# Both narrow attentions with two heads on row halves, stacks loaded ahead, three PSUM banks in turn

## The chip, the cores and the metric

The kernel runs on one core of one Trainium2 chip. The metric is the device time of one execution in microseconds (us). The kernel before took 1265.03 us, the median of three runs between 1259.82 and 1267.17.

## The reference, cut to what matters

The program is a two-layer gated network over x of 2 x 512 x 256 with a context of 2 x 1024 x 256. The change touches only the two attentions of the first layer's first half. Each has 2 batches x 16 heads = 32 pairs of batch and head, with 512 queries; the first has 1,024 keys (the context), the second 512 (x itself).

```python
x = x + tanh(g_xattn[0]) * _L0_xattn_ref(_layernorm(x), ctx_1024, mask, ...)

def _L0_xattn_ref(input_tensor, ctx_tensor, ctx_attn_mask, ...):   # H = 16 heads, D = 256
    ca = _mha(input_tensor, ctx_tensor, ctx_attn_mask, cq_w, cq_b, ck_w, ck_b, cv_w, cv_b)
    x = _self_output(ca, input_tensor, co_w, co_b, co_g, co_be)
    sa = _mha(x, x, None, sq_w, sq_b, sk_w, sk_b, sv_w, sv_b)
    x = _self_output(sa, x, so_w, so_b, so_g, so_be)
    ...

def _mha(x, ctx, mask, ...):
    q, k, v = split_heads(x @ qw + qb), split_heads(ctx @ kw + kb), split_heads(ctx @ vw + vb)
    scores = einsum('bqhd,bkhd->bhqk', q, k) / sqrt(16)
    if mask is not None: scores = scores + mask
    return einsum('bhqk,bkhd->bqhd', softmax(scores, axis=-1), v)
```

The heads are 16 wide, hence "narrow". What follows (an FFN with 4-bit weights, a second cross attention with heads of 64, a mixture of experts) is the same in both kernels.

## The kernel before

The stages: the prologue (layernorm, projections of q, k and v, stores of q and k) runs to about 59 us, the first attention (1,024 keys, with a mask) to 288, its output projection and the projections of the second to 337, the second attention (512 keys, no mask) to 477. Each stage is a block: one function for each engine, and a barrier that all engines reach before the next block begins.

**One round** handles two heads of 512 queries; there are 16 rounds in each attention (32 pairs). A round has `tiles` steps, one for each 128 keys: 8 in the first attention, 4 in the second. Each head's q and k stand in SBUF as a *stack* of 48 rows (16 features, three parts of an fp16 split), and one matmul over the stack gives q times k. Four stacks are held in turn (`bufs` = 4).

Each pair of scores is computed twice. First come **candidates** (queries on the output's rows, L1335 in `paired_attention`, L983 in `narrow_attention`), which VectorE reduces to the maximum of each query (L1466, L1101). The maxima of a round are turned into a row by TensorE (L1425, L1057), copied by ScalarE and loaded by DMA as the **shift row** (L1537, L1168) below the q stack, so that the **scores** (keys on the output's rows, L1344, L1000) come out with the maximum already subtracted. ScalarE takes their exponential (L1440, L1072) into `probs`, the **weighted** product with v runs on TensorE (L1367, L1027) for two steps at a time, and once a round ScalarE draws the result (`drawn`) to SBUF, TensorE turns it (`turned`, L1412, L1044) and VectorE divides it (L1120). Candidates run `lead` = tiles + 9 steps ahead of the weighted product, scores two steps ahead.

**The two forms.** `paired_attention` (first attention) has the two heads on row halves: head 0 in rows 0 to 48, head 1 in rows 64 to 112, each matmul contracting 49 or 50 rows. Its step on TensorE is candidates of head 0, scores of head 1, half of a weighted product (256 of the 512 queries), candidates of head 1, scores of head 0. `narrow_attention` (second attention) has both heads in all rows (97 and 99 contracted, k filled with zeros where the other head stands) and needs three loads for a stack, where the paired form needs four, or six with the mask row. Its step is both scores, candidates of head 0, at every other step the whole weighted product, candidates of head 1.

**PSUM banks.** Banks 0 to 3 hold scores, bank 6 the weighted product. Candidates of head 0 use bank 4, those of head 1 bank 5. Bank 7 is shared by the turned heads and the maxima row. Each use waits until the one before it in its bank was read.

**SP**, whose queue issues all the loads in order, first fills four stacks (for the first attention from L1515, L1518, L1522), two values, the parameters, then runs once a round: wait for the row of maxima and load the shift row into the next stack (L1537, L1168); wait for the round's last scores and load the stack four rounds on (L1145, L1149); wait for the weighted product and load the values two rounds on (L1528, L1159). In the kernel before, the block of the attention begins with fills of ones or zeros in q and k; the stack loads wait for these.

Of the kernel before, what the change touches and what calls it, by code (L numbers as in the profile page):

```python
# [20 lines left out]
P = 128  # L21
# [578 lines left out]
class Prologue:  # L600
# [256 lines left out]
    def build(self, loads, mask_store, raw_loads):  # L857
        m = self.m
        self.others = len(loads[-1])
        with m.block() as block:  # L860
            @block.sync
            def _(sp):
                self.load(sp, *loads)
                for dst, source in raw_loads:
                    sp.dma_start(dst, source).then_inc(m.raw_loaded.sem, 16)

                sp.wait_ge(m.finished.sem, m.finished.at(1))
                mask_store(sp)
                self.run.store(sp)

                sp.wait_ge(m.stored.sem, m.stored.at(16 * B + self.run.transfers()))

# [34 lines left out]
def narrow_attention(m, ident, fold, q_scr, k_scr, values, result, n_keys, mask_rows=None, mask_bias=None,  # L907
                     preload=(), aside=None):
# [26 lines left out]
    bufs = 4  # L935
    body = bufs * tiles
    lead = tiles + 9
    lag = lead // tiles
    masked = mask_rows is not None
    loads = 3 + 2 * masked  # L940
    stack = 3 * HEAD_W
    mask_at = 2 * stack
    shift_at = mask_at + 1
    all_rows = shift_at + 2
    start = 3
    loops = (units - start - lead) // body
    with ExitStack() as mem:
# [3 lines left out]
        q_buf = sb("q_buf", [P, bufs, NQ], F16)  # L951
        k_buf = sb("k_buf", [P, bufs, 2, n_keys], F16)
        ones = sb("ones", [1, n_keys], F16)
# [11 lines left out]
        def candidate_bank(h):  # L965
            return m.psum[:, 4 + h, :]

        turned = m.psum[:, 7, 0:QT * 64]
        row_view = m.psum[0:2 * QT, 7, QT * 64:QT * 64 + P]
# [5 lines left out]
        def candidates(pe, base, v, h):  # L975

            if has(base, v):
                r, j = divmod(v, tiles)
                t, c = divmod(j, halves)
                if not isinstance(base, int) or base + v >= 1:  # L980

                    pe.wait_ge(m.maxed.sem, m.maxed.at(base * 2 + (2 * v + h - 1)))
                pe.matmul(candidate_bank(h), q_buf[0:shift_at, r % bufs, t * P:(t + 1) * P],  # L983
                          k_buf[0:shift_at, r % bufs, h, c * BANK:(c + 1) * BANK],
                          start=True, stop=True).then_inc(m.candidates.sem, 1)


        def pe_step(pe, base, base_round, k):
            u = k + 2
            if has(base, u):  # L990
                r, j = divmod(u, tiles)
                if j == 0:

                    pe.wait_ge(m.shift_loaded[r % 2].sem,
                               m.shift_loaded[r % 2].at(0) + (base_round // 2 + (r // 2 + 1)) * 32)
                if not isinstance(base, int) or base + u >= 2:

                    pe.wait_ge(m.probs.sem, m.probs.at(base + (u - 1)))
                for h in range(2):
                    ins = pe.matmul(score_banks(u)[:, h, :],  # L1000
                                    k_buf[0:all_rows, r % bufs, h, j * P:(j + 1) * P],
                                    q_buf[0:all_rows, r % bufs, :], start=True, stop=True)
                ins.then_inc(m.scores.sem, 1)
            v = k + lead
            if has(base, v) and v % tiles == 0:

                r = v // tiles
                signal = m.stack_loaded[r % bufs]
                pe.wait_ge(signal.sem,
                           signal.at(0) + (base_round // bufs + (r // bufs + 1)) * (16 * loads))  # L1010

            candidates(pe, base, v, 0)
            if k % 2 == 1 and has(base, k):
                r, j = divmod(k, tiles)
                if j == 1:

                    pe.wait_ge(m.values_loaded[r % 2].sem,
                               m.values_loaded[r % 2].at(0) + (base_round // 2 + (r // 2 + 1)) * 16)
                    if not isinstance(base, int) or base_round + r >= 1:

                        pe.wait_ge(m.drawn.sem, m.drawn.at(base_round + r))

                pe.wait_ge(m.probs.sem, m.probs.at(base + (k + 1)))
                for odd in range(2):
                    for h in range(2):
                        at = 64 * odd + 32 * h
                        ins = pe.matmul(m.psum[at:at + V_COLS, 6, :], v_buf[:, r % 2, h, j - 1 + odd, :],  # L1027
                                        probs[:, (k - 1 + odd) % 4, h, :], start=j == 1,
                                        stop=j == tiles - 1)
                ins.then_inc(m.weighted.sem, 2)  # L1030
            candidates(pe, base, v, 1)
            if k % tiles == 1 and has(base, k - tiles):

# [228 lines left out]

# [1941 lines left out]
```

## Time and profile before

| | |
|---|---|
| median of three runs | 1265.03 us (1259.82 to 1267.17) |
| the profiled execution | 1261.74 us, its span 1260.0 |
| mean granted TensorE clock | 0.919 |
| TensorE busy | 1078.8 us (86%) |
| VectorE busy | 863.3 (69%) |
| ScalarE busy | 620.0 (49%) |
| GpSimd busy | 484.8 (38%) |

The stages, by the busy time of each engine in windows of the span:

| stage | us | TensorE | VectorE | ScalarE | clock |
|---|---|---|---|---|---|
| prologue, 0 to 58.9 | 58.9 | 36.0 | 37.2 | 22.7 | 0.97 |
| first attention, 58.9 to 288 | 229.1 | 205.1 | 180.8 | 154.1 | 0.93 |
| projections, 288 to 337 | 49.0 | 35.4 | 32.6 | 14.5 | 0.72 |
| second attention, 337 to 477 | 140.0 | 126.3 | 94.0 | 75.2 | 0.91 |
| the rest, to 1260 | 783.0 | 676.1 | 518.6 | 353.5 | 0.93 |

PE is TensorE, DVE VectorE, ACT ScalarE, POOL GpSimd, and SP the engine that issues DMAs; SPq is its queue of instructions. In a row "L1335 MATMUL psum<-k_buf,q_buf 49*128 49x512 f16" the line of the kernel comes first, then output and inputs, then the tile's shape. "[0.39 <-PE psum L1344]" is the idle time ahead of an instruction and what ended it. A clock of 1.00 is full speed (2.4 GHz), 0.50 is half. Matmuls of one row half overlap with those of the other in these rows, so it is their starts that tell the pace.

### The profile page before, as it was taken

The page shows a single profiled execution, that of the slowest core. Times are in us where ns is not written, and L with a number is a line of the kernel's source. Part 1 is how long each engine was busy: PE and PEld are TensorE (multiplying, and loading weights), DVE is VectorE, ACT ScalarE, POOL GpSimd, SP SyncE. Part 2 cuts the span into 40 slices and gives each one's busy share as a digit, 9 for nine tenths or more (in the row PEclk, how much of TensorE's full clock was granted, in tenths as well). Part 3 has the DMA queues.
Part 4 walks back from the last instruction along what each step waited for, and adds up shares of the span by engine and source line. Part 5 has one row for each costly group of instructions (what it writes and reads, how often), then busy time and mean ns, then how long its engine had stood idle before and what let it go on. Part 6 is the DMA issues. An engine that isn't in the chain of part 4 may idle for free. (4 is left out here: it accounts for less than half of the span.)

```text
span 1260.0 us, 24199 instructions
## 1 busy us (share of the span) xinstructions
PE 1078.8 (86%) x8434; PEld 618.6 (49%) x8434; DVE 863.3 (69%) x1612; ACT 620.0 (49%) x945; POOL 484.8 (38%) x432
## 2 busy tenths in 40 slices
PE   4779999996789996874648989999878999999995
PEld 2413333333323334362435457777755666666664
DVE  4788888837577746677646579999867455544442
ACT  4217877783145674415442468888732244422221
POOL 4179999000284000104550038885002144444432
PEclk9959999996779997886878999999979999999998
DMA  6361111100521110000000525554010244422222
GB/s 217 135 180 38 55 36 54 36 18 1 159 85 47 42 30 1 1 1 1 1 1 31 186 60 172 165 161 126 9 34 14 72 96 113 91 45 39 44 39 59
DMA packets 55871, 84.75 MB, mean 67 GB/s; under 512 B 10256, under 2 KB 37904, under 8 KB 55504
## 3 DMA queue, kind: packets, MB, share of 16 engines
q1 hardware_dynamic: 43280, 54.36, 13.7%
q0 software_dynamic: 12496, 29.10, 9.9%
q8 instruction: 63, 1.03, 0.3%
q14 instruction: 32, 0.26, 0.1%
HBM read 55.40 MB, written 22.71 MB: 62 GB/s over the span
## 5 line engine op out<-in xcount | busy, mean ns | idle before, releaser
L1466 DVE TENSOR_REDUCE part_max<-psum 128x1 f32<-128x512 f32 x256 | 165.2, 686 | 15.9 <-PE psum L1335 13.4
L1440 ACT ACTIVATE probs<-psum,mask_bias 128x1024 f32<-128x1024 f32 x128 | 141.4, 1113 | 47.0 <-PE psum L1344 44.7
L1335 PE MATMUL psum<-k_buf,q_buf 49*128 49x512 f16 x256 | 102.8, 419 | 21.6 <-DMA k_buf<-mask_scr 9.9
L2586 POOL DMA_INDIRECT sums_dram<-weighted_rows,rows_of x39 | 61.8, 1586 | 153.2 <-DVE weighted_rows L2797 143.1
L1101 DVE TENSOR_REDUCE neg_max<-psum 128x1 f32<-128x512 f32 x128 | 84.3, 688 | 26.3 <-PE psum L983 22.5
L1344 PE MATMUL psum<-q_buf,k_buf 50*128 50x512 f16 x256 | 97.2, 393 | 1.3 <-ACT probs L1440 1.2
L2722 ACT ACTIVATE hidden_hi<-psum 128x640 f16<-128x640 f32 x47 | 33.1, 704 | 119.5 <-PE psum L2640 119.5
L2784 DVE TENSOR_TENSOR prod<-psum,silu 128x682 f32<-128x682 f32 x47 | 40.8, 868 | 65.8 <-ACT silu L2740 65.8
L189 PE MATMUL psum<-experts,slot_x_hi 128*128 x234 | 83.1, 355 | 2.1 <-issue 1.9
L1737 ACT ACTIVATE xt_hi<-psum 128x512 f16<-128x512 f32 x128 | 70.3, 595 | 29.1 <-PE psum L1699 28.9
L1367 PE MATMUL psum<-probs,v_buf 128*32 128x256 f32 x1024 | 82.5, 395 | 1.0 <-ACT probs L1440 0.6
L190 PE MATMUL psum<-experts,slot_x_hi 128*128 x234 | 83.0, 355 | 0.0
L191 PE MATMUL psum<-experts,slot_x_lo 128*128 x234 | 82.9, 354 | 0.0
L1745 DVE SCALAR_TENSOR_TENSOR xt_lo<-psum,xt_hi 128x512 f16<-128x512 f32 x128 | 81.8, 680 | 1.1 <-ACT xt_hi L1737 1.1
L1752 DVE TENSOR_REDUCE neg_max<-psum 128x1 f32<-128x1024 f32 x64 | 78.1, 1222 | 4.6 <-PE psum L1687 2.6
L1335 PEld LDWEIGHTS psum<-k_buf,q_buf 49*128 49x128 f16 x256 | 23.7, 94 | 109.2 <-DVE part_max L1466 87.8
L2740 ACT ACTIVATE silu<-psum 128x682 f32<-128x682 f32 x47 | 34.8, 740 | 84.0 <-PE psum L191 83.9
L1072 ACT ACTIVATE probs<-psum 128x1024 f32<-128x1024 f32 x64 | 61.9, 1015 | 22.0 <-PE psum L1000 22.0
L1727 ACT ACTIVATE ffn_weights<-psum,neg_max 128x1024 f32<-128x1024 f32 x64 | 71.4, 1116 | 1.1 <-DVE neg_max L1752 1.1
L189 PE MATMUL psum<-experts,hidden_hi 128*128 (+1 forms) x235 | 64.9, 276 | 6.9 <-DVE hidden_tails L2769 6.9
L2766 DVE TENSOR_TENSOR hidden_lo<-psum,hidden_hi 128x640 f16<-128x640 f32 x47 | 38.7, 824 | 46.5 <-ACT hidden_tails L2724 46.5
L1699 PE MATMUL psum<-ident,ffn_weights 128*128 128x128 f32 x512 | 68.5, 275 | 2.0 <-DVE xt_lo L1745 0.9
(458 smaller groups left out, 2980.6 us busy)
## 6 DMA issues: line engine op xcount, KB each, us to landing
z<-in_moe POOLq DMA_DIRECT2D x18, 512.0 KB, 4.1
z<-in_moe SPq DMA_DIRECT2D x9, 512.0 KB, 3.5
k_scr<-k_t_hi SPq DMA_DIRECT2D x16, 256.0 KB
v_buf<-values SPq DMA_DIRECT2D x16, 256.0 KB, 2.4
k_buf<-k_scr SPq DMA_DIRECT2D x32, 128.0 KB, 2.9
k_scr<-k_t_lo SPq DMA_DIRECT2D x12, 256.0 KB
k_buf<-k_scr SPq DMA_DIRECT2D x32, 96.0 KB
z<-in_moe POOLq DMA_DIRECT2D x6, 468.0 KB, 3.8
```

What stands on the lines that cost most here:

```text
L189: pe.matmul(out, w_hi, x_hi, start=first, stop=False)
L190: pe.matmul(out, w_hi, x_lo, start=False, stop=False)
L191: return pe.matmul(out, w_lo, x_hi, start=False, stop=last)
L1101: dve.tensor_reduce(neg_max[:, r % 2, h, t:t + 1], candidate_bank(h), AX.X, ALU.max, negate=True).then_inc(m.maxed.sem, 1)
L1335: pe.matmul(candidate_bank(h), q_buf[rows, r % bufs, t * P:(t + 1) * P], k_buf[rows, r % bufs, c * BANK:(c + 1) * BANK], start=True, stop= ...
L1344: ins = pe.matmul(score_banks(u)[:, h, :], k_buf[rows, r % bufs, j * P:(j + 1) * P], q_buf[rows, r % bufs, :], start=True, stop=True)
L1367: ins = pe.matmul(m.psum[at:at + V_COLS, 6, cols], v_buf[:, r % 2, h, j - 1 + odd, :], probs[:, (k - 1 + odd) % 4, h, cols], start=j == 1 ...
L1440: act.activation(probs[:, u % 4, :, :], score_banks(u), ACT.Exp, bias=bias, scale=scale).then_inc(m.probs.sem, 1)
L1466: dve.tensor_reduce(part_max[:, r % 2, h, t, c:c + 1], candidate_bank(h), AX.X, ALU.max).then_inc(m.maxed.sem, 1)
L1727: act.activation(probs[:, u % 2, :], m.psum[:, (u % 2) * 2:(u % 2) * 2 + halves, :] .rearrange("p h q -> p (h q)"), ACT.Exp, bias=neg_max[ ...
L1745: dve.scalar_tensor_tensor(pt_lo[:, u % 2, h * 4:(h + 1) * 4, :], turn_bank(u, h).rearrange("p (j q) -> p j q", q=P), PROBS_FACTOR, pt_hi[ ...
L1752: dve.tensor_reduce(neg_max[:, u % 4:u % 4 + 1], m.psum[:, (u % 2) * 2:(u % 2) * 2 + halves, :], AX.XY, ALU.max, negate=True).then_inc(m.m ...
```

## The change

Both attentions now run in `paired_attention`; `narrow_attention` is deleted.

1. `BankRing`: banks 4, 5 and 7 are used in turn by everything that used 4, 5 or 7: candidates, turned heads, maxima row. With 8 tiles a round has 16 + 2 = 18 uses, a multiple of three. With 4 tiles it has 8 + 2 = 10, and two spare uses, which nobody makes, are counted after step 2 to bring it to 12. Each use waits for the reader of the last real use of its bank.
2. `PairedStacks`: the q and k stacks live outside the attention block. Their rows of ones are filled once (for the first attention VectorE fills k and GpSimd fills q at the head of the prologue; for the second GpSimd fills both in the block of the projections), and the first four stacks are loaded by SP at the end of the block ahead, after the stores of q and k have landed: 4 x 6 loads for the first attention, 4 x 4 for the second.
3. The second attention has the step and the row halves of the paired form, weighted products of 256 columns, and four loads for a stack. Its own fills and its row of ones go.
4. `start`, the number of steps written out ahead of the loop, is 4 where it was 3; the second attention's loop makes two trips instead of three, and more steps are written out behind it.

```diff
@@ class Prologue
                 sp.wait_ge(m.stored.sem, m.stored.at(16 * B + self.run.transfers()))
+                stacks.load_first(sp)
...
             def _(dve):
+                stacks.set_key_rows(dve)
                 self.on_vector(dve)
...
             def _(pool):
+                stacks.set_query_rows(pool)
                 self.on_pool(pool)
@@ 
+class BankRing:
+    banks = (4, 5, 7)
+
+    def __init__(self, tiles, lead):
+        self.tiles, self.lead = tiles, lead
+        self.spare = -(2 * tiles + 2) % len(self.banks)
+        self.per_round = 2 * tiles + 2 + self.spare
+
+    def uses(self, k):
+        j = k % self.tiles
+        return [("candidates", 0), ("candidates", 1)] + [("turned", 0)] * (j == 1) + \
+            [("row", 0)] * ((k + self.lead) % self.tiles == 1) + [("spare", 0)] * (self.spare * (j == 2))
...
+class PairedStacks:
+    def __init__(self, m, sb, q_scr, k_scr, n_keys, mask_rows=None):
+        self.q = sb("q_stacks", [P, self.bufs, NQ], F16)
+        self.k = sb("k_stacks", [P, self.bufs, n_keys], F16)
+        self.loads = 4 if mask_rows is None else 6
...
+    def set_key_rows(self, dve):
+        for at in (32, 96):
+            dve.memset(self.k[at:at + 32, :, :], 1.0).then_inc(self.m.constants.sem, 1)
...
+    def load_first(self, sp):
+        sp.wait_ge(self.m.constants.sem, self.m.constants.at(4))
+        for r in range(self.bufs):
+            self.load(sp, r, r)
@@ paired_attention
-    start = 3
+    start = 4
...
-        turned = m.psum[:, 7, 0:QT * 64]
-        row_view = m.psum[0:2 * QT, 7, QT * 64:QT * 64 + P]
+        def candidate_bank(v, h):
+            return m.psum[:, ring.bank(v - lead, ("candidates", h)), :]
...
@@ the second projection
                 def set_ones(pool):
                     pool.memset(values1[:, :, :, HEAD_W:], 1.0).then_inc(m.rows_set.sem, 1)
+                    pool.wait_ge(m.rows_set.sem, m.rows_set.at(1))
+                    stacks.set_query_rows(pool)
+                    stacks.set_key_rows(pool)
...
-                            NarrowValuesJob(wv, x_views, values1, TT, co["sv_b"][:, :], ones_set)], set_ones)
+                            NarrowValuesJob(wv, x_views, values1, TT, co["sv_b"][:, :], ones_set)], set_ones, stacks.load_first)
...
-                narrow_attention(m, ident[:, :], fold[:, :], q0_scr, k1_scr, values1, result, NQ,
+                paired_attention(m, ident[:, :], fold[:, :], stacks, values1, result, NQ,
                                  preload=so_loads + f_loads, aside=split_and_add)
```

TensorE in the loop of the second attention, before: three steps from the middle of a round, with the scores (L1000) ahead of the candidates (L983) and the weighted product (L1027) in whole rows of 512.

```order
L983 MATMUL psum<-k_buf,q_buf 128x512 [waits maxed]
L998 REGISTER_ALU
L1000 MATMUL psum<-q_buf,k_buf 128x512 [waits probs]
L1000 MATMUL psum<-q_buf,k_buf 128x512
L982 REGISTER_ALU [waits stack_loaded_1]
L983 MATMUL psum<-k_buf,q_buf 128x512 [waits maxed]
L1027 MATMUL psum<-probs,v_buf 32x512 [waits probs]
L1027 MATMUL psum<-probs,v_buf 32x512 x3
L982 REGISTER_ALU
L983 MATMUL psum<-k_buf,q_buf 128x512 [waits maxed]
```

The same place in the changed kernel.

```order
L1073 MATMUL psum<-k_stacks,q_stacks 128x512 [waits maxed]
L1082 MATMUL psum<-q_stacks,k_stacks 128x512
L1118 ISA
L1053 REGISTER_ALU [waits stack_loaded_1]
L1073 MATMUL psum<-k_stacks,q_stacks 128x512 [waits maxed]
L1130 REGISTER_ALU
L1082 MATMUL psum<-q_stacks,k_stacks 128x512 [waits probs]
L1105 MATMUL psum<-probs,v_buf 32x256 [waits probs]
L1105 MATMUL psum<-probs,v_buf 32x256 x3
```

The first candidates (L1073) and with them the wait for the new stack now stand ahead of the step's scores (L1082), and candidates and scores alternate.

SP in one round of the second attention, before: shift row, stack (three loads), values.

```order
L1168 DMA q_buf<-shift_row 1x4x128 [waits row_copied]
L1168 DMA q_buf<-shift_row 1x4x128
L1193 REGISTER_ALU
L1145 ISA [waits scores]
L1145 DMA q_buf<-q_scr 96x512
L1149 DMA k_buf<-k_scr 48x512
L1149 ISA
L1149 DMA k_buf<-k_scr 48x512
L1159 ISA [waits weighted]
L1159 DMA v_buf<-values_1 128x256
```

And in the changed kernel.

```order
L1244 DMA q_stacks<-shift_row 1x4x128 [waits row_copied]
L1244 DMA q_stacks<-shift_row 1x4x128
L1259 REGISTER_ALU
L971 ISA [waits scores]
L971 DMA q_stacks<-q_scr 48x512
L973 DMA k_stacks<-k_scr 48x512
L971 ISA
L971 DMA q_stacks<-q_scr 48x512
L973 DMA k_stacks<-k_scr 48x512
L1235 ISA [waits weighted]
L1235 DMA v_buf<-values_1 128x256
```

The order of the three kinds is the same; the stack has one load more.

SP at the end of the prologue's block, before: the block ends behind the last stores, and the first stack load follows the barrier.

```order
L440 DMA k_scr<-k_t_hi 128x1024
L440 DMA k_scr<-k_t_lo 128x1024
L860 UNCONDITIONAL_BRANCH [waits stored]
L1541 UNCONDITIONAL_BRANCH [waits barrier_Pool_Activation_PE_DVE_SP_release]
L1515 DMA q_buf<-q_scr 48x512 [waits ready,rows_set]
L1518 DMA k_buf<-k_scr 48x1024
L1522 DMA k_buf<-mask_scr 1x1024
```

In the changed kernel.

```order
L440 DMA k_scr<-k_t_hi 128x1024
L440 DMA k_scr<-k_t_lo 128x1024
L971 DMA q_stacks<-q_scr 48x512 [waits constants,stored]
L973 DMA k_stacks<-k_scr 48x1024
L976 DMA k_stacks<-mask_scr 1x1024
L971 DMA q_stacks<-q_scr 48x512
```

The 24 loads of four stacks now stand ahead of the block's end, and only the barrier and the loads of values follow.

## Rows read from the trace of the kernel before

**Rows 1.** Timeline, TensorE, first attention: start us, us, engine, line, operation, out<-in.

```profile
123.48 0.39 PE L1335 MATMUL psum<-k_buf,q_buf 49*128 49x512 f16 x1
123.48 0.39 PE L1344 MATMUL psum<-q_buf,k_buf 50*128 50x512 f16 x1
123.75 0.39 PE L1335 MATMUL psum<-k_buf,q_buf 49*128 49x512 f16 x1
...
124.14 0.64 PE L1367 MATMUL psum<-probs,v_buf 128*32 128x256 f32 x8
124.72 0.39 PE L1335 MATMUL psum<-k_buf,q_buf 49*128 49x512 f16 x1
...
125.25 0.39 PE L1335 MATMUL psum<-k_buf,q_buf 49*128 49x512 f16 x1
...
126.22 0.39 PE L1335 MATMUL psum<-k_buf,q_buf 49*128 49x512 f16 x1
```

**Rows 2.** Timeline, VectorE, the same stretch: a run of four reductions.

```profile
123.90 2.53 DVE L1466 TENSOR_REDUCE part_max<-psum 128x1 f32<-128x512 f32 x4 [0.21 <-PE psum L1335]
```

**Rows 3.** Timeline, ScalarE, the same stretch: one exponential.

```profile
126.76 1.11 ACT L1440 ACTIVATE probs<-psum,mask_bias 128x1024 f32<-128x1024 f32 x1 [0.39 <-PE psum L1344]
```

**Rows 4.** Timeline, TensorE, around the maxima row and turned heads.

```profile
130.42 0.39 PE L1335 MATMUL psum<-k_buf,q_buf 49*128 49x512 f16 x1
...
131.06 0.39 PE L1335 MATMUL psum<-k_buf,q_buf 49*128 49x512 f16 x1
...
131.95 0.39 PE L1335 MATMUL psum<-k_buf,q_buf 49*128 49x512 f16 x1
...
133.30 0.39 PE L1335 MATMUL psum<-k_buf,q_buf 49*128 49x512 f16 x1
```

**Rows 5.** Timeline, SP: program head, last store, first and last first-stack loads.

```profile
1.90 0.45 SPq L644 DMA_DIRECT2D res<-in_x  x1
...
51.48 0.65 SPq L440 DMA_DIRECT2D k_scr<-k_t_lo  x1
...
62.62 0.35 SPq L1515 DMA_DIRECT2D q_buf<-q_scr  x1
...
71.92 0.28 SPq L1522 DMA_DIRECT2D k_buf<-mask_scr  x1
```

**Rows 6.** Waits, SP, 50 to 60 us: us in total, times, longest.

```profile
SPq L860 <- DMA k_scr<-k_t_lo: 2.4, 1, 2.4
```

**Rows 7.** Timeline, TensorE: first candidates, first scores' step, second attention's first scores.

```profile
68.04 0.61 PE L1335 MATMUL psum<-k_buf,q_buf 49*128 49x512 f16 x2 [9.92 <-DMA k_buf<-mask_scr]
...
89.21 0.60 PE L1335 MATMUL psum<-k_buf,q_buf 49*128 49x512 f16 x1 [0.18 <-DVE part_max L1466]
...
359.10 1.01 PE L1000 MATMUL psum<-q_buf,k_buf 99*128 99x512 f16 x2 [3.06 <-DMA q_buf<-shift_row]
```

**Rows 8.** Timeline, VectorE: program head, first reductions, fills of 512 columns.

```profile
5.75 1.41 DVE L778 BATCH_NORM_STATS2 stats<-res 128x6 f32<-128x256 f32 x4 [5.75 <-DMA ident<-in_identity]
...
9.18 1.41 DVE L778 BATCH_NORM_STATS2 stats<-res 128x6 f32<-128x256 f32 x4 [1.41 <-DMA res<-in_x]
...
68.69 11.02 DVE L1466 TENSOR_REDUCE part_max<-psum 128x1 f32<-128x512 f32 x16 [0.30 <-PE psum L1335]
...
337.14 2.11 DVE L1234 MEMSET k_buf<- 128x512 uint32 x4 [1.21 <-PEq L572]
```

**Rows 9.** Timeline, VectorE, second attention: the division, eight rounds apart.

```profile
382.33 0.29 DVE L1120 TENSOR_TENSOR heads_out<-psum,recip 128x128 f32 x1 [0.17 <-DVE recip L1116]
...
442.71 0.29 DVE L1120 TENSOR_TENSOR heads_out<-psum,recip 128x128 f32 x1 [0.17 <-DVE recip L1116]
```

**Rows 10.** Timeline, SP, second attention: one round.

```profile
377.37 0.57 SPq L1159 DMA_DIRECT2D v_buf<-values  x1
378.05 1.22 SPq L1168 DMA_DIRECT2D q_buf<-shift_row  x2
379.76 0.33 SPq L1145 DMA_DIRECT2D q_buf<-q_scr  x1
380.18 0.89 SPq L1149 DMA_DIRECT2D k_buf<-k_scr  x2
```

**Rows 11.** DMA rate in 40 slices of 0.15 us from 379 to 385.

```profile
GB/s 34 2 5 0 0 0 7 0 0 0 0 48 130 266 246 130 116 41 137 150 48 0 0 0 0 0 0 0 0 0 0 0 0 0 0 0 0 0 0 0
```

More of the change, by code:

```diff
@@ L904, in build, with place, bank, users_before @@
             signal.close(1)
-def narrow_attention(m, ident, fold, q_scr, k_scr, values, result, n_keys, mask_rows=None, mask_bias=None,
-                     preload=(), aside=None):
+class BankRing:
[8 more added lines that the diff above has]
+            [("row", 0)] * ((k + self.lead) % self.tiles == 1) + [("spare", 0)] * (self.spare * (j == 2))
+    def place(self, k, use):
+        first = k - k % self.tiles
+        passed = sum(len(self.uses(i)) for i in range(first, k))
+        return k // self.tiles * self.per_round + passed + self.uses(k).index(use)
+    def bank(self, k, use):
+        return self.banks[self.place(k, use) % len(self.banks)]
+    def users_before(self, k, use):
+        line = [(i, u) for i in range(k - 2 * self.tiles, k) for u in self.uses(i)]
+        line += [(k, u) for u in self.uses(k)]
+        at = line.index((k, use))
+        return line[at - len(self.banks)::-len(self.banks)]
@@ L934, in narrow_attention @@
     scale = float(HEAD_W) ** -0.5
-    bufs = 4
+    bufs = stacks.bufs
     body = bufs * tiles
     lead = tiles + 9
[L938 to L944, printed above, removed]
-    start = 3
+    masked = mask_bias is not None
+    loads = stacks.loads
+    shift_at = stacks.rows + masked
+    q_buf, k_buf = stacks.q, stacks.k
+    all_rows = shift_at + 1
+    start = 4
     loops = (units - start - lead) // body
+    ring = BankRing(tiles, lead)
     with ExitStack() as mem:
@@ L1242, in narrow_attention @@
-    m.ready.close(bufs)
-    m.rows_set.close(1)
-    m.loaded.close(len(preload) * 16)
-    m.constants.close(2 * bufs * 16)
-    for signal in m.stack_loaded:
-        signal.close(16 * loads * (rounds // bufs))
-    for signal in m.shift_loaded:
-        signal.close(32 * (rounds // 2))
-    for signal in m.values_loaded:
-        signal.close(16 * (rounds // 2))
-    for signal in (m.scores, m.probs, m.weighted):
-        signal.close(units)
-    for signal in (m.candidates, m.maxed):
-        signal.close(2 * units)
@@ L1403, in pe_step @@
                 pe.wait_ge(m.drawn.sem, m.drawn.at(base_round + (r + 1)))
-                rows = base_round + (r + lag + 1)
-                if not isinstance(rows, int) or rows <= rounds:
-                    pe.wait_ge(m.row_copied.sem, m.row_copied.at(rows))
-                else:
-                    pe.wait_ge(m.finished.sem, m.finished.at(base_round + r))
+                wait_for_bank(pe, base, base_round, k, ("turned", 0))
+                turned = turned_heads(k)
                 for t in range(QT):
@@ L1601, in _ @@
                 rest(dve, dve_step)
[L1603 to L1604 removed]
+    m.constants.close(4)
     m.loaded.close(len(preload) * 16)
```

360 lines of the change are left out of this document (54 added, 306 removed).

## The prediction

> **What bounds the kernel now.** I read four things in turn: the timeline of each engine in one period of the first attention, the same in the second, the starts of both, and the timeline of the DMA queue (SP), whose instructions run strictly in order. The page's busy shares are of no help, since they average over ten stages and the diff touches two.
>
> First attention, full speed. One step is: candidates c0 beside scores s1 (other row half), the weighted product w, candidates c1 beside scores s0, then c0 again. Two steps take 126.22 - 123.48 = 2.74 us [rows 1], though TensorE by itself needs 1.24 (123.48 to 124.72, with c0 to w 0.4, w to c1 0.58, c1 to c0 0.27). The rest is a loop through two engines: c1 at 123.48, its reduction at 123.90, the next reduction 0.61 later (four in 2.53, each 0.69) [rows 2], its end at 125.20, and only then c0 at 125.25 into the same bank, w, c1 at 126.22. With two candidate banks this loop sets the pace. Once a round the maxima row and the turned heads come on top: 130.42 to 131.06 is 0.64 instead of 0.27, 131.95 to 133.30 is 1.35 instead of 0.27 [rows 4], together 1.45.
>
> Second attention: a round of four steps takes (442.71 - 382.33) / 8 = 7.55 us [rows 9]. Here the narrow form fills all rows, so candidates and scores follow each other.
>
> **The change part by part.**
>
> *Third bank, first attention.* The loop above goes, since c0 may run while the reduction of the bank before is under way. Next in line is the loop through ScalarE and the two score banks: s0 at 126.22, its exponential at 126.76 [rows 3], 1.11 long, 0.05 of handing over, s1, 0.31 to w, 0.58 to s0: 0.54 + 1.11 + 0.05 + 0.31 + 0.58 = 2.59 for two steps. A round of eight steps is two steps at TensorE's own pace around the row and the turned heads (2 x 1.24 + 1.45 = 3.93) and three such loops: 3.93 + 3 x 2.59 = 11.70. The same sum with 2.74 gives 12.15. VectorE needs 16 x 0.61 and about 1.1 for the division, 10.9, and is not late. So -0.45 a round, 13 rounds: -5.9. Bounds: 0 if the score loop is as long as the present one, and -11 if the round falls to TensorE's 8 x 1.24 + 1.45 = 11.37.
>
> *Third bank, candidates alone.* Ahead of the first scores VectorE reduces 16 times in 11.02, 0.69 apart [rows 8], because at half clock a matmul (0.6) ends just as the other bank is done. With three banks it can run at 0.61 [rows 2]. From 68.04 to the first scores at 89.21 [rows 7] there are 30 reductions: 30 x 0.076 = -2.3, between 0 and -2.5. The half-clock steps before the first w gain some -0.5.
>
> *Stacks loaded in the block ahead.* Today the last store is issued by 52.13 [rows 5] and SP waits 2.4 for it [rows 6], to 54.5; the first candidates start at 68.04 [rows 7], 13.5 later, held by loads that are issued only from 62.62, after the barrier and the memsets. After the change the loads are issued from 54.5 on, but all 24 stand ahead of the barrier that every engine waits at: 71.92 + 0.28 - 62.62 = 9.6 [rows 5], and 0.6 to start: 10.2. So -3.3, not the whole of the landing.
>
> *Memsets at the head of the program.* VectorE now fills two blocks of 4,096 columns before anything else. The trace has four fills of 512 (32-bit) in 2.11, the last of them 0.49 long, so 0.54 apart [rows 8]: 1.05 ns a column, 4.3 for a block, 8.6 for both. They start where other engines do, at 1.9 [rows 5], and end at 10.5. VectorE's first work starts at 5.75 today, needs 2.0 until it waits, and its second batch starts at 9.18 after 1.41 of waiting [rows 8]. It will start at 12.5: +3.3, and as ScalarE, TensorE and the stores follow from it, the whole first block moves, the 54.5 included. Bounds: +2 if a fill is as quick as the shortest rows read, +3.6. GpSimd's two fills (its queue is free until the same load lands) cost nothing; so do its fills in the second projection, in a stretch where only the stores of seven and more us later need them. The rows decide here; the Trainium skill, "VectorE: DVE Perf Modes", section on zero memsets, says that a memset takes one cycle per element whatever the type. By its 0.96 GHz a block would be 4.27, an estimate with which the row's 1.05 ns agrees.
>
> *Second attention, start.* Sixteen loads ahead of its barrier put the first candidates 3 later. But the first scores waited 3.06 at 359.10 for the maxima row [rows 7], because SP had rows of ones, values and parameters queued ahead of it; those of ones are gone. I take 0, with -2 to +3.
>
> *Second attention, rounds.* Count from c0 of step 0. TensorE alone: 4 x 1.24 + 1.45 = 6.41. The ring has a catch, though: with ten uses a round it skips two slots after step 2, so c0 of step 3 takes the bank of the c1 just before it. It waits 0.42 for the reduction to start, 0.69 for it to run and 0.05, 1.16 instead of 0.27: 7.30. Then the queue. w of step 0 ends at 0.39 + 0.64 = 1.03; SP sends values at about 1.2, the two shift rows 0.68 later (378.05 - 377.37) in 1.22 [rows 10]; the packets of the second one, begun at 378.7, move at 380.0 (the 7 in the seventh slice of 0.15) [rows 11], so it lands at 4.0 to 4.2, when s1 of step 2 wants it at 4.0. The stack: its buffer is free when s0 of step 1 (at 2.58) is done, SP sees that near 3.25, and four loads take some 1.75 where three take 1.31 (379.76 to 381.07) [rows 10]: the last is issued at 5.0, its packets end 1.1 later (now 382.15) [rows 11], the signal 0.3 to 0.5 after that: 6.4 to 6.6. The c0 of step 3 wants this stack at 3.93 + 0.97 + 1.16 = 6.06. So the round is 7.8, 7.3 to 8.2: +0.25 over 12 rounds, +3.0 (-3 to +8). In the narrow form the scores go ahead of the candidates in each step, so the stack was wanted 0.9 later, and with three loads it came earlier: nothing of this shows in the trace of before.
>
> By the Trainium skill, "DMA: Bandwidth & Descriptors", section on the fixed cost, a transfer has about 2.0 us of it; the row shows 1.3 from issue to packets, and by 2.0 the shift row would come 0.5 late, an estimate that would put the round near 8.1.
>
> *Second attention, tail.* In two rounds without candidates, w, values, shift row and its landing (0.64 + 0.15 + 0.68 + 0.64 + 1.5 = 3.6) are longer than TensorE's way (about 2.8): +1.5.
>
> Sum: 3.3 - 3.3 - 2.3 - 0.5 - 5.9 + 0 + 3.0 + 1.5 = -4.2. The profiled execution took 1261.74, so 1257.5; against the median of 1265.03 it is 1260.8. I take 1259. Half a per cent (6.3 us) is about what a measurement of this kernel tells from no change.
>
> **The rivals.** *A, the loads land in time:* the stack is there at 6.0 and the round is 7.30, or the score loop falls to 2.50. Then -3 instead of +3, and 1 less in the tail: some -11, 1252. For it: the packets end 1.1 after the last issue, and the margin is half a us. *B, the SP queue as the new bound:* from the point where the stack lands after 6.06, each us later costs 12 us. Four loads at half a us and a landing of 2 give c0 at 7.2 and rounds of 8.4 to 8.6: +12 in place of +3, and with the tail and a start that is not caught up +14 in all for this stage; with only half the gain in the first one, +7: 1270. Against it: three loads land in 2.4 now. *C, the score loop is no shorter:* the first attention keeps its pace, only the candidates alone gain: +1, 1264. For it: the 0.54 to the exponential varies with what runs beside it. That row halves do not overlap can be left out: [rows 1] show c1 and the following c0 0.27 apart with s0 beside it.
>
> **How the numbers follow.** Forecast 0.40 (its own range 1254 to 1264), A 0.27, B 0.15, C 0.18. Faster by over 0.5%: 0.14 of the forecast, 0.24 of A, 0.38. Slower: 0.14 of B and 0.02 of C, 0.16. Within: 0.46. The range of 1246 to 1270 leaves out the ends of A and B.
>
> **What would show it.** VectorE's first statistics at 10.5 instead of 5.75, and every landmark of the first block 3.3 later; the first block's barrier behind the 24th load; reductions 0.61 apart before the first scores; rounds of 11.7 there. In the second: rounds near 7.8 in which c0 of step 3 waits for a load, with a VectorE pause of over 0.5 once a round. If that c0 waits for VectorE alone and rounds are 7.3, A holds; if the rounds exceed 8.2, B; rounds of 12.1 in the first attention are C. I am wrong altogether if TensorE's granted clock falls in the second attention, where it now pauses every round.

## The result, and the profile after

The changed kernel is slower: 1269.7 us against 1259.91 for the kernel before (medians of 20 runs each), a ratio of 1.0061 (95% interval 1.0040 to 1.0083). Its runs spread from 1261.2 to 1285.6, those of before from 1254.2 to 1267.2. The profiled executions are 9.6 us apart in span, 1269.6 against 1260.0, with a mean granted clock of 0.903 against 0.919. The forecast was 1259, in a range from 1246 to 1270. Medians here and below are over all executions of a kernel, while the ratios leave out those over 1.5% above its fastest, which are three of the changed kernel's twenty (its median without them is 1268.68).

Where the 9.6 us are, by landmarks of both traces:

| landmark | before | after | change |
|---|---|---|---|
| last store of the first block issued (SP) | 51.48 | 55.27 | +3.8 |
| first candidates | 68.04 | 68.39 | +0.4 |
| first draw of the first attention | 106.10 | 102.77 | -3.3 |
| its last draw | 286.01 | 274.56 | -11.5 |
| first candidates, second attention | 340.42 | 331.70 | -8.7 |
| first scores | 359.10 | 347.73 | -11.4 |
| first draw | 369.79 | 362.32 | -7.5 |
| twelfth draw | 452.81 | 459.19 | +6.4 |
| first copy behind the attention (L373) | 477.62 | 486.13 | +8.5 |
| end | 1260.0 | 1269.6 | +9.6 |

So the first attention gains 11.5 us, more than forecast, and the second loses 20. Timeline of ScalarE in the first attention, draws of two rounds and the exponentials between which the loop now runs (start us, us, then the operation):

```profile
102.77 0.60 ACT L1177 ACTIVATE out_sb<-psum 128x512 f32<-128x512 f32 x1
114.30 0.60 ACT L1177 ACTIVATE out_sb<-psum 128x512 f32<-128x512 f32 x1
...
121.11 2.23 ACT L1168 ACTIVATE probs<-psum,mask_bias 128x1024 f32<-128x1024 f32 x2 [0.38 <-PE psum L1082]
123.72 2.22 ACT L1168 ACTIVATE probs<-psum,mask_bias 128x1024 f32<-128x1024 f32 x2 [0.38 <-PE psum L1082]
```

Two steps take 123.72 - 121.11 = 2.61 where [rows 1] had 2.74; the forecast had 2.59 for the loop through ScalarE. Ahead of the first scores VectorE's reductions are 10.05 / 16 = 0.63 apart where [rows 8] had 0.69, and VectorE's fills stand at the program's head:

```profile
2.82 3.47 DVE L962 MEMSET k_stacks<- 32x4096 f16 x1 [2.82 <-PEq L174]
7.20 3.47 DVE L962 MEMSET k_stacks<- 32x4096 f16 x1 [0.91 <-issue]
10.70 1.40 DVE L778 BATCH_NORM_STATS2 stats<-res 128x6 f32<-128x256 f32 x4
...
69.00 10.05 DVE L1194 TENSOR_REDUCE part_max<-psum 128x1 f32<-128x512 f32 x16 [8.30 <-PE psum L1073]
```

Now one round of the second attention, TensorE's timeline. c0 is the first L1073 of a step; the one at 404.69 is c0 of step 3.

```profile
402.16 0.38 PE L1082 MATMUL psum<-q_stacks,k_stacks 49*128 49x512 f16 x1
402.47 0.64 PE L1105 MATMUL psum<-probs,v_buf 128*32 128x256 f32 x8
403.05 0.39 PE L1073 MATMUL psum<-k_stacks,q_stacks 48*128 48x512 f16 x1
403.05 0.39 PE L1082 MATMUL psum<-q_stacks,k_stacks 49*128 49x512 f16 x1
404.69 0.38 PE L1073 MATMUL psum<-k_stacks,q_stacks 48*128 48x512 f16 x1 [1.25 <-DMA k_stacks<-k_scr]
404.82 0.38 PE L1082 MATMUL psum<-q_stacks,k_stacks 49*128 49x512 f16 x1
405.13 1.08 PE L1105 MATMUL psum<-probs,v_buf 128*32 128x256 f32 x8
```

TensorE stands still for 1.25 us until the stack has landed, and right behind it the same product takes 1.08 where it took 0.64: the granted clock has gone to its lower level (1.2 GHz). SP's timeline of the same round shows why the stack is late, and answers to [rows 10]:

```profile
399.07 0.57 SPq L1235 DMA_DIRECT2D v_buf<-values  x1
399.76 1.24 SPq L1244 DMA_DIRECT2D q_stacks<-shift_row  x2
401.30 0.33 SPq L971 DMA_DIRECT2D q_stacks<-q_scr  x1
401.72 0.37 SPq L973 DMA_DIRECT2D k_stacks<-k_scr  x1
402.29 0.32 SPq L971 DMA_DIRECT2D q_stacks<-q_scr  x1
402.70 0.37 SPq L973 DMA_DIRECT2D k_stacks<-k_scr  x1
```

The loads follow the shift row 0.3 us behind it. From the start of the last one's issue to c0 it is 404.69 - 402.70 = 1.99 us, from its end (403.07) 1.62. TensorE's waits from 375 to 460 us (total, times, longest); the kernel before has no row in this view:

```profile
PE psum L1073 <- DMA k_stacks<-k_scr: 12.5, 10, 1.4
PE psum L1082 <- DMA q_stacks<-shift_row: 0.4, 2, 0.2
```

The rounds are read from the draws. From the eighth draw on:

```profile
425.49 0.59 ACT L1177 ACTIVATE out_sb<-psum 128x512 f32<-128x512 f32 x1
433.61 0.59 ACT L1177 ACTIVATE out_sb<-psum 128x512 f32<-128x512 f32 x1
442.67 0.60 ACT L1177 ACTIVATE out_sb<-psum 128x512 f32<-128x512 f32 x1 [0.41 <-PE psum L1105]
450.43 0.59 ACT L1177 ACTIVATE out_sb<-psum 128x512 f32<-128x512 f32 x1
```

Where the clock is full a round is 7.8 to 8.2 us (450.43 - 442.67 = 7.76, 433.61 - 425.49 = 8.12; the one above, c0 of step 3 at 396.72 and 404.69, is 7.97), 8.0 on average. Where it falls for a part of the round it is up to 9.2, and the first round, all at half clock, takes 373.93 - 362.32 = 11.61. The average of eleven is 8.81, against 7.55. The windows (length, busy time of TensorE, its weight loads, VectorE, ScalarE, GpSimd, granted clock, DMA share, GB/s), of after:

```profile
325.00:374.00 49.00, 34.35 (x146) 7.74 (x146) 28.15 (x45) 13.04 (x17) 35.03 (x51) 0.52 0.34 92
...
362.32:459.19 96.87, 83.11 (x640) 29.42 (x638) 63.09 (x110) 52.11 (x67) 19.12 (x25) 0.85 0.14 38
...
380.00:460.00 80.00, 68.31 (x549) 23.95 (x548) 53.67 (x94) 44.04 (x56) 3.12 (x1) 0.89 0.14 38
```

And of before:

```profile
339.00:363.00 24.00, 17.36 (x36) 3.64 (x36) 16.44 (x27) 3.87 (x5) 16.92 (x16) 0.51 0.57 163
363.00:460.00 97.00, 93.52 (x538) 33.31 (x536) 73.90 (x127) 59.77 (x78) 27.34 (x41) 1.00 0.14 41
```

Before, the half clock lasts 24 us at the start and does not come back; after, it lasts some 48 and comes back in between. From the first draw to the twelfth the mean clock is 0.85, which is 29 of 96.87 us at half clock.

### The profile page after: what moved, and what is told of

Same layout as the page of the kernel before. It is cut to its first block and busy times, and to the rows that moved or that the text cites. A ratio compares the mean times of both kernels' runs of the same rounds, so it can differ in the third digit from the quotient of the medians.

```text
span 1269.6 us, 24592 instructions
## 1 busy us (share of the span) xinstructions
PE 1080.9 (85%) x8690; PEld 615.0 (48%) x8690; DVE 855.1 (67%) x1602; ACT 621.2 (49%) x945; POOL 489.7 (39%) x434
## 3 DMA queue, kind: packets, MB, share of 16 engines
q1 hardware_dynamic: 43280, 54.35, 13.8%
## 5 line engine op out<-in xcount | busy, mean ns | idle before, releaser
L1073 PE MATMUL psum<-k_stacks,q_stacks 49*128 49x512 f16 (+1 forms) x384 | 148.1, 439 | 39.4 <-DMA k_stacks<-k_scr 14.6
L1194 DVE TENSOR_REDUCE part_max<-psum 128x1 f32<-128x512 f32 x256 | 161.0, 684 | 16.4 <-PE psum L1073 12.9
L1082 PE MATMUL psum<-q_stacks,k_stacks 50*128 50x512 f16 (+1 forms) x384 | 144.6, 411 | 2.6 <-ACT probs L1168 1.6
L1105 PE MATMUL psum<-probs,v_buf 128*32 128x256 f32 x1536 | 130.4, 415 | 1.8 <-issue 1.2
L1073 PEld LDWEIGHTS psum<-k_stacks,q_stacks 49*128 49x128 f16 (+1 forms) x384 | 30.1, 95 | 152.8 <-DVE part_max L1194 54.0
L1168 ACT ACTIVATE probs<-psum 128x1024 f32<-128x1024 f32 x64 | 64.9, 1018 | 53.1 <-PE psum L1082 52.5
```

Of the source, the lines that this page charges most:

```text
L1073: pe.matmul(candidate_bank(v, h), q_buf[rows, r % bufs, t * P:(t + 1) * P], k_buf[rows, r % bufs, c * BANK:(c + 1) * BANK], start=True, st ...
L1082: ins = pe.matmul(score_banks(u)[:, h, :], k_buf[rows, r % bufs, j * P:(j + 1) * P], q_buf[rows, r % bufs, :], start=True, stop=True)
L1105: ins = pe.matmul(m.psum[at:at + V_COLS, 6, cols], v_buf[:, r % 2, h, j - 1 + odd, :], probs[:, (k - 1 + odd) % 4, h, cols], start=j == 1 ...
L1168: act.activation(probs[:, u % 4, :, :], score_banks(u), ACT.Exp, bias=bias, scale=scale).then_inc(m.probs.sem, 1)
L1194: dve.tensor_reduce(part_max[:, r % 2, h, t, c:c + 1], candidate_bank(v, h), AX.X, ALU.max).then_inc(m.maxed.sem, 1)
```

## The experiments

The theory: (1) the first attention gained as its traces show, and all of the loss is in the second; there (2) the stack's landing is the latest wait of the round, and (3) the pause it makes each round keeps or brings the half clock. The rivals: the ring's skipped slots, SP's order of loads, or a shift of the later stages.

**Only the first attention changed.**

```diff
-                paired_attention(m, ident[:, :], fold[:, :], stacks, values1, result, NQ,
+                narrow_attention(m, ident[:, :], fold[:, :], q0_scr, k1_scr, values1, result, NQ,
                                  preload=so_loads + f_loads, aside=split_and_add)
```

> The first attention, its stacks loaded ahead and the fills are as in the changed kernel; the second attention is the narrow form of the kernel before. Theory 1 (all of the loss is in the second attention): the last draw of the first attention comes at about 274.6 us as in the changed kernel (286.0 before), the second attention takes 137 us again (340.4 to 477.6 before), and the span is 1260.0 - 11.4 = 1248.6, 1% under the kernel before. Theory 2 (the later stages lose by the change of times ahead of them, by the clock): the span stays above 1255.

Measured: 1248.61 us, ratio 0.9905 (0.9880 to 0.9931); last draw of the first attention at 274.50, first copy behind the second at 466.31, rounds of 7.55 there. Theory 1, as expected: the change's first half is worth 11 us, its second half costs 21 (1269.7 against 1248.6).

**Candidates 11 steps ahead.** A stack's buffer comes free with the last scores of a round, and the next stack is wanted by the candidates `lead` steps ahead of the product. A lead of 11 puts the need two steps later. It changes three more things: two steps of candidates less stand ahead of the first scores, the maxima row's slot in the ring moves from step 0 to step 2, and the loop makes three trips again.

```diff
-    lead = tiles + 9
+    lead = tiles + 9 if mask_bias is not None else tiles + 7
```

> As the changed kernel, but the candidates of the second attention run 11 steps ahead instead of 13, so a stack is wanted two steps (over 3 us) later after its buffer came free. Theory 1 (the stack's loads set the round): the wait of L1073 for k_stacks goes (12.5 us in ten rounds), rounds of 8.2 and 9 become 7.3 to 7.6, and with the pauses the half clock inside the stage goes too: 10 to 16 us less than the changed kernel, 1254 to 1260. Theory 2 (three banks, skipped slots and half-width products set it): rounds stay above 8, the wait moves to VectorE, and the time is within 3 us of the changed kernel.

Measured: 1251.04 (ratio 0.9937, 0.9911 to 0.9964), 18.7 us under the changed kernel and more than expected. Its waits of TensorE from 375 to 460 us:

```profile
PE psum L1073 <- ACT shift_row L1183: 3.6, 10, 0.4
PE psum L1082 <- DMA q_stacks<-shift_row: 1.4, 5, 0.5
```

and its windows:

```profile
325.00:360.00 35.00, 23.42 (x94) 4.31 (x94) 20.90 (x33) 9.56 (x12) 22.92 (x27) 0.51 0.43 122
360.00:440.00 80.00, 74.01 (x634) 28.67 (x630) 61.56 (x110) 49.97 (x66) 20.94 (x29) 1.00 0.15 44
```

The wait for the stack is gone, rounds are 7.28 to 7.68 (7.38 on average of nine), the clock is 1.00 throughout them, and its seven runs spread over 6.6 us, where the changed kernel's twenty spread over 24. The eleven rounds take 81.1 us where they took 96.9, so 15.8 us of the gain are theirs; the first scores come 3.5 us earlier (344.20 against 347.73).

One round more, from the twelfth draw at 439.42 to 448.31, takes 8.89, and in it the half clock is back although no stack is late:

```profile
442.88 0.38 PE L1082 MATMUL psum<-q_stacks,k_stacks 49*128 49x512 f16 x1 [0.45 <-DMA q_stacks<-shift_row]
...
444.82 0.39 PE L1073 MATMUL psum<-k_stacks,q_stacks 48*128 48x512 f16 x1 [0.36 <-ACT shift_row L1183]
...
445.22 1.04 PE L1105 MATMUL psum<-probs,v_buf 128*32 128x256 f32 x8
```

That bears out (2). For (3) it shows that nearly the same work without the long pauses keeps the clock in ten rounds, and that shorter waits (here 0.45 and 0.36) can be followed by the half clock too.

**The shift row behind the stack.**

```diff
+                if not masked:
+                    load_shift(sp, 1, 1, 1)
...
-                        load_shift(sp, g * bufs + (r + 1), (r + 1) % 2, (r + 1) % bufs)
+                        if masked:
+                            load_shift(sp, g * bufs + (r + 1), (r + 1) % 2, (r + 1) % bufs)
...
                         stacks.load(sp, g * bufs + (r + bufs), r)
+                        if not masked:
+                            load_shift(sp, g * bufs + (r + 2), r % 2, (r + 2) % bufs)
```

> As the changed kernel, but in the second attention SP issues the shift row of two rounds on straight behind the stack's loads, and no longer between the values and the stack. Theory 1 (SP's queue delays the stack): the stack's loads start when the last scores of the round are done, about 0.7 to 1 us earlier in the round, the wait of L1073 for k_stacks falls from 1.2 to about 0.4, rounds of about 7.5: some 8 to 12 us less than the changed kernel. Theory 2 (the buffer comes free too late, whatever the queue): the wait of 1.2 stays within 0.3 and the time is within 3 us of the changed kernel.

Measured: 1263.97 (ratio 1.0025, 1.0000 to 1.0051), 5.7 less than the changed kernel. Both expectations hold half. Rounds at full clock are 7.4 to 7.7 where they were 7.8 to 8.2, so SP's order did cost 0.3 to 0.5 a round; but TensorE still waits at each of them:

```profile
437.91 0.39 PE L1073 MATMUL psum<-k_stacks,q_stacks 48*128 48x512 f16 x1 [1.24 <-DMA k_stacks<-k_scr]
...
445.34 0.39 PE L1073 MATMUL psum<-k_stacks,q_stacks 48*128 48x512 f16 x1 [1.24 <-DMA k_stacks<-k_scr]
```

SP now waits for the last scores itself (12.3 us in nine rounds), so the buffer is used again as early as can be and still too late. The half clock came back in this run too (0.89 from 400 to 432 us).

**The skipped slots, with and without the wait for the stack.** Two runs move them: the first at a lead of 13, the second at 11.

```diff
-            [("row", 0)] * ((k + self.lead) % self.tiles == 1) + [("spare", 0)] * (self.spare * (j == 2))
+            [("row", 0)] * ((k + self.lead) % self.tiles == 1) + [("spare", 0)] * (self.spare > 0 and j in (0, 2))
```

> As the changed kernel (candidates 13 steps ahead), but the two slots that the ring skips in the second attention stand after steps 0 and 2, one each. Theory 1 (the stack's landing is the later of the two waits at step 3): c0 of step 3 still waits about 1.2 us for k_stacks, rounds at full clock stay at 8.2, and the time is within 3 us of the changed kernel's 1269. Theory 2 (the reuse of the bank sets the round): the wait goes, rounds of 7.4, 10 us less.

Measured: 1275.09 (ratio 1.0109, 1.0079 to 1.0139), some 5 more than the changed kernel where at most 3 were expected: more of its rounds fall to the half clock (nine of eleven between first and twelfth draw, against eight, and for longer). At full clock they take 8.05 and 8.24, no less than before the edit. c0 of step 3 has the same wait, and a wait of 0.55 for a reduction is new:

```profile
407.35 0.38 PE L1073 MATMUL psum<-k_stacks,q_stacks 48*128 48x512 f16 x1 [1.25 <-DMA k_stacks<-k_scr]
```

In the second run the slots stand after steps 0 and 1 (`j in (0, 1)`), and the lead is 11.

> As the run with candidates 11 steps ahead in the second attention, but the two slots that the ring skips stand after steps 0 and 1, so that no candidates take the bank of the use right before them. In that run c0 of step 3 waited 0.36 for the copy of the maxima row in each round of 7.30. Theory 1 (the ring's skipped slots cost this): the wait goes and rounds are 6.9 to 7.0, 4 us less in all. Theory 2 (the loop through ScalarE or the shift row is as long): rounds stay within 0.1 of 7.30.

Measured: 1249.59 (ratio 0.9926, 0.9898 to 0.9955). The 3.6 us of waits for the copy of the maxima row are gone and rounds go from 7.38 to 7.09 on average: the ring's skipping costs 0.3 a round, and that shows only once the stack is no longer late. In the total, 1.5 us, it can't be told from nothing.

**Two banks again in the first attention.**

```diff
+class TwoBanks(BankRing):
+
+    def bank(self, k, use):
+        return 4 + use[1] if use[0] == "candidates" else 7
...
-    ring = BankRing(tiles, lead)
+    ring = (TwoBanks if masked else BankRing)(tiles, lead)
```

> As the changed kernel, but the first attention has two candidate banks (4 and 5) and one for turned heads and maxima row (7), as before; the second attention keeps the ring. Theory 1 (the third bank takes away the loop through the reduction): rounds of the first attention go from 11.61 back to 12.27 and the reductions ahead of the first scores from 0.63 apart to 0.69; the last draw of the first attention comes 13 x 0.66 + 2 = 10.5 us later than 274.6. Theory 2 (the paired step or the earlier start gained it): the last draw moves by less than 3 us.

Measured: 1282.3 (ratio 1.0145, 1.0098 to 1.0192). The total says little, with four runs from 1271.5 to 1293.5 and a profiled span of 1291.7. The first attention alone is read here, whose rounds ran at full clock: 12.28 each (draws at 107.76 and 255.13, twelve apart), reductions ahead of the first scores 11.02 / 16 = 0.69 apart, last draw 13.3 later, of which 1.1 came from its prologue.

```profile
70.09 11.02 DVE L1207 TENSOR_REDUCE part_max<-psum 128x1 f32<-128x512 f32 x16 [5.41 <-PE psum L1086]
```

The third bank is what gained: 12 us.

**The fills.** GpSimd takes over VectorE's, first behind its small work at the program's head.

```diff
-                stacks.set_key_rows(dve)
                 self.on_vector(dve)
...
         pool.tensor_copy(self.ident16, self.ident).then_inc(m.initial.sem, 1)
+        pool.wait_ge(m.initial.sem, m.initial.at(1))
+        stacks.set_key_rows(pool)
+        pool.wait_ge(m.constants.sem, m.constants.at(4))
```

> As the changed kernel, but GpSimd fills the key rows too, behind its small work at the program's head, and VectorE does none. Theory 1 (VectorE's two fills shift the whole prologue): its first statistics come at 5.8 instead of 10.7, the last store of the block at 51.5 to 52 instead of 55.3, and the time is 3.5 us less than the changed kernel. Theory 2 (something else in the prologue takes its place, as GpSimd's own fills delaying the fp16 identity): less than 1.5 us.

Measured: 1269.19 (ratio 1.0069, 1.0041 to 1.0096), no difference in the total; the last store comes at 53.0 instead of 55.3, 2.3 us earlier and not 3.8. Timeline of VectorE:

```profile
7.45 0.38 DVE L784 BATCH_NORM_AGGREGATE mv<-stats 128x2 f32<-128x6 f32 x4
7.87 2.71 DVE L787 TENSOR_SCALAR rstd<-mv 128x4 f32<-128x4 f32 x1
9.24 1.40 DVE L781 BATCH_NORM_STATS2 stats<-res 128x6 f32<-128x256 f32 x4
10.68 0.38 DVE L784 BATCH_NORM_AGGREGATE mv<-stats 128x2 f32<-128x6 f32 x4
11.09 3.04 DVE L787 TENSOR_SCALAR rstd<-mv 128x4 f32<-128x4 f32 x1
```

and of GpSimd:

```profile
7.05 7.06 POOL L964 MEMSET k_stacks<- 32x4096 f16 x2
```

The TENSOR_SCALAR takes 0.17 in the changed kernel. Each of the two long ones ends about when one of GpSimd's two fills does (7.05 + 3.53 = 10.58 and 14.11). The Trainium skill, "SBUF — State Buffer", section "Who interferes with whom", says that VectorE and GpSimd share one pair of ports, that `tensor_scalar` can ask for it, and that whoever comes first holds it for its whole instruction; the rows agree. Next, the fills stand behind GpSimd's last work of the block.

```diff
                 self.on_pool(pool)
+                pool.wait_ge(m.rows_set.sem, m.rows_set.at(1))
+                stacks.set_key_rows(pool)
```

> As the changed kernel, but GpSimd fills the key rows behind its last work of the prologue (from about 33 us), and not beside VectorE's small operations at its head, where in the run with GpSimd's fills at 7 to 14 us three of VectorE's took 2.7 to 3.0 us instead of 0.17. Theory 1 (the fills cost nothing where VectorE runs no operation that they block): the first statistics at 5.8, the last store of the block at 51.5 and all landmarks of the first attention 3.5 to 3.8 us earlier than in the changed kernel. Theory 2 (they block VectorE there too): rows of VectorE between 33 and 41 us over 1 us long, and under 2 us of gain.

Measured: 1267.34 (ratio 1.0049, 1.0021 to 1.0077). The fills run from 32.6 to 39.6 us, no row of VectorE there is longer than in the changed kernel, and the last store is at 51.32, the last draw of the first attention at 270.68: 3.9 us earlier, all of it. The totals of these two runs say little, since the second attention's clock moves them by more.

**Two stacks ahead of the barrier, two behind it.**

```diff
-        for r in range(self.bufs):
+        for r in range(2):
             self.load(sp, r, r)
...
             def _(sp):
+                for r in range(2, bufs):
+                    stacks.load(sp, r, r)
                 for r in range(2):
                     load_values(sp, r, r)
```

> As the changed kernel, but only two of the four stacks are loaded ahead of the barrier in either attention, the other two right behind it. Theory 1 (the barrier waits for the last load): the first candidates come at about 62.5 us instead of 68.4 and in the second attention 3.7 us earlier after the end of the projections; the first attention's last draw is 6 us earlier. Theory 2 (the first scores or the values then wait instead): the first draw of the first attention moves by less than 3 us, since the maxima row's load stands behind the loads that were moved.

Measured: 1259.19 (ratio 0.9982, 0.9958 to 1.0006), 10.5 us under the changed kernel, of which its starts account for 8.3. Its profiled span is 1272.4, with the half clock in much of the second attention, so only the starts are read here: first candidates at 63.67 (4.7 earlier), the first attention's draws 4.7 earlier from first to last, the second attention's first candidates 8.3 earlier, 3.6 of them its own. The draws of the first attention show that nothing there became late. The barrier behind the last load is a price of loading ahead that half the loads need not pay.

**Together.** Three runs combine these. The narrow second attention with the late fills and two stacks ahead:

> First attention with three banks, two stacks ahead of the barrier and GpSimd's late fills; second attention narrow as before. If the single gains add up: the run with the narrow second attention had 1248.6; 3.9 less for the fills (last store at 51.3 instead of 55.2) and 4.6 less for the barrier make 1240. If they cover one another, or the half clock takes them back: 1245 or more.

Measured: 1241.3 (ratio 0.9829, 0.9801 to 0.9856). The paired one, with a lead of 11, slots after steps 0 and 1, late fills, two stacks ahead:

> Both attentions paired with three banks, the second with candidates 11 steps ahead and the skipped slots after steps 0 and 1; two stacks ahead of either barrier; GpSimd's late fills. If the single gains add up: 1249.6 of the run with these slots, less 3.9 for the fills, 4.7 and 3.6 for the two barriers, 1237.5, a little under the narrow one. If the second attention's clock falls again in some runs: above 1243 and a wide spread.

Measured: 1236.95 (ratio 0.9819, 0.9790 to 0.9848). And one stack ahead (`range(1)`, `range(1, bufs)`):

> As the run before it, but a single stack is loaded ahead of either barrier. Theory 1 (the barrier still waits for the last load): first candidates 1 to 1.2 us earlier in the first attention (six loads of 0.39 less, but they now wait for the first stack's landing) and 1.5 in the second, 1235. Theory 2 (the landing of the first stack sets the start already): no difference over 0.5 us in the starts.

Measured: 1233.86 (ratio 0.9776, 0.9748 to 0.9803), the fastest, 36 us under the changed kernel. The candidates start 1.3 us earlier and every draw of the first attention 2.2 us earlier (its first at 92.14 against 94.31), the second attention's first draw 2.4. Of the 1.5 expected at the second attention's start nothing came: its first candidates are 0.95 earlier where the first attention alone had given 2.15, and they now wait for their own stack. The single gains add up in all three to within 2 us.

Does the paired second attention pay, once the stack has the time to land? From the first attention's last draw to the first copy behind the second it takes 467.36 - 273.87 = 193.5 us with four stacks ahead, where the narrow form takes 466.31 - 274.50 = 191.8 (totals 1249.59 and 1248.61): no gain. With two ahead it takes 454.73 - 266.09 = 188.6, where the narrow form beside it takes 461.36 - 268.08 = 193.3. In the totals that is 1236.95 against 1241.3, with ratios whose intervals overlap. So the third bank in the first attention is a clear gain, and the paired form in the second a likely one of 3 to 5 us, and only together with fewer loads ahead of its barrier.

## Why the prediction was wrong

*Right.* The fills at the head (+3.3; measured +3.8) and the early loads that give it back (first candidates +0.4 in all). The fills' end at 10.5 (10.70 measured) came of two misses that cancel: they began at 2.82 and not at 1.9, and took 7.9 and not 8.6. The reductions alone (-2.3 and -0.5; from the first candidates to the first draw it is 3.7 less). The barrier of the second attention and its caught-up start: first candidates 2.7 later against the stage's own clock, first scores level (0, as taken). The tail (+1.5; +2.1).

*Right in mechanism, off in size.* The rounds of the first attention: -0.45 was taken, -0.66 measured. The new pace was right (three loops of 2.59; 2.61 measured, rounds 11.61 for 11.70); it was the old round that the sum gave as 12.15 when the draws say 12.27. The sum should have been made against the measured round. Undoing the third bank gave the 12 us back. Rival C is out.

The second attention's stack: the round was forecast at 7.8 (7.3 to 8.2) and is 8.0 at full clock, 7.8 to 8.2. In the round above step 0 begins at 397.95, the last load's issue ends 5.12 later (5.0 was taken), and c0 of step 3 follows at 6.74 (6.4 to 6.6 was taken for the landing), 1.62 behind the issue's end where 1.4 to 1.6 was taken. By the 2.0 us of the Trainium skill, "DMA: Bandwidth & Descriptors", which the prediction held against the shift row alone, the stack would land 2.0 behind the start of its last issue; the trace agrees, with 1.99. The wait for the bank, counted at 1.16, was covered by the later one for the stack and cost nothing, as the run with the slots apart shows; with neither late the round is 7.09.

*The step that failed: TensorE's clock in the second attention, which the sum put at nothing.* The term "So the round is 7.8, 7.3 to 8.2: +0.25 over 12 rounds, +3.0 (-3 to +8)" holds for full clock only. The text ended with "I am wrong altogether if TensorE's granted clock falls in the second attention, where it now pauses every round", and gave this neither a price nor a chance. Measured: 8.81 on average of eleven rounds, +13.8. At full clock, 11 x 0.45 = 5.0 of them (2 to 7 for rounds of 7.8 to 8.2), inside the range that was given. The other 8.8 are the half clock's. An estimate from the same trace gives as much: 29 us of these rounds passed at half clock, where a round takes 11.61 and not 8.0, so 29 x (1 - 8.0 / 11.61) = 9.

The stage loses 20 us from its first scores to its end: 3.9 to the first draw, 13.8 in the rounds, 2.1 in the tail. The 3.9 had no term either. They too passed at half clock: it lasts until 374, 12 us beyond the first draw, where in the kernel before it ended at 363, 6 us ahead of it. Together 12.7 of the 20 go with the half clock. A last 1.1 came behind the attention.

The lead of 11 takes away the long pauses and with them 18.7 us, 15.8 of them in eleven rounds, where the wait alone is 12.5 in ten. Rival B had the total (1270), but not the way to it: its rounds of 8.4 to 8.6 did not come at full clock, and it took half the gain of the first attention and no half clock. That the measured 1269.7 still lies at the edge of the range is luck as well: the first attention gained 2.8 us more than its terms (11.5 for 8.7) while the second lost far more.

What stays open: why the clock falls behind some pauses of 1.25 us and not behind others (at 396.7 it held), and why the paired form's start stays at half clock for longer. The late stack has only a part in that: from the first scores to the first draw it is 14.6 us in the changed kernel, 358.30 - 344.20 = 14.1 with a lead of 11, where no stack is late, and 10.6 to 10.7 in the narrow form.

## What to carry to other kernels

When a buffer is refilled in a ring, write down for each round the time at which it comes free and the time at which it is wanted, and put the whole way between: the queue's turn, all loads, and from the start of the last issue to the waiting instruction (2.0 us here). A margin of half a microsecond is none; a shorter lead of the consumer can buy it for little (here 1.4 us of waits for the shift row in 85). A wait on TensorE that comes back each round must be priced with the half clock that may follow it (here 5 us for the longer rounds and 9 for the clock). And of loads put ahead of a barrier, only those belong there that the first instruction behind it needs.

## What the runs showed of the hardware

A small VectorE operation of 0.17 us took 2.71 and 3.04 while GpSimd filled SBUF, but scalar-tensor operations and reductions beside the same fills, later in the block, kept their time. TensorE's granted clock fell to its lower level right behind a pause of 1.25 us in a stage that was otherwise nearly full, and held behind others as long. Without these pauses the stage kept 1.00, but for one fall behind waits of 0.45 and 0.36 us. Two rows of VectorE fills read 3.47 each, but the second starts 4.38 behind the first and the pair took 7.9 us.
